# Four PSUM accumulators in the FFN stages, and an early layer-norm start of the second FFN

**Profile.** How to read it: one execution, slowest core, us unless ns; L and a number is a source line. 1 busy time by engine, 2 the same in 40 slices (tenths; PEclk the granted TensorE clock), 3 DMA queues, 4 the chain that set the end, 5 groups by cost and what they waited for, 6 DMA issues and landing times.

```text
span 4160.7 us, 53931 instructions; the slowest of 8 cores (4147.2 to 4160.7 us)
## 1 busy us (share of the span) xinstructions
PE 3674.0 (88%) x19856; PEld 1933.2 (46%) x19856; DVE 1719.7 (41%) x3040; ACT 813.3 (20%) x1306; POOL 237.1 (6%) x267
## 2 busy tenths in 40 slices
PE   5799788888899978889889988888898998889889
PEld 2355344444445534444444544444454553444444
DVE  6732233335672233333666223333366522333333
ACT  3311111121221111111222111111122211111111
POOL 1000000000100000000100000000010000100000
PEclk9899899999999989999999999999999998999999
DMA  4221334553200134445310122345431012344521
GB/s 151 91 76 41 111 112 147 176 182 123 92 1 36 43 124 132 152 154 170 137 66 6 41 97 86 128 156 173 167 127 36 11 46 102 97 132 162 181 93 71
DMA packets 113165, 440.10 MB, mean 106 GB/s; under 512 B 13552, under 2 KB 13552, under 8 KB 110864
## 3 DMA queue, kind: packets, MB, share of 16 engines
q1 hardware_dynamic: 84560, 333.75, 24.4%
q0 software_dynamic: 18560, 67.26, 4.6%
q10 hardware_dynamic: 9792, 35.66, 2.2%
HBM read 361.11 MB, written 75.50 MB: 105 GB/s over the span
## 4 chain that ended last, share of the span: by engine, by line
PE 77%; DVE 10%; DMA 5%; ACT 4%; issue 4%; DVEq 0%; ACTq 0%; POOL 0%; POOLq 0%; SPq 0%
PE psB L424 10%; PE psC L424 10%; PE psB L798 8%; PE psB L576 8%; PE psC L798 8%; PE psC L576 8%; PE psD L851 7%; PE psD L854 6%; PE psD L355 4%; PE psE L720 3%; DMA vr<-v_scr 3%; PE psF L547 2%; DVE yfml L788 2%; DVE y L764 2%; PE psD L774 2%
## 5 line engine op out<-in xcount | busy, mean ns | idle before, releaser
L729 ACT ACTIVATE e_sb<-psE,cbias 128x128 f32<-128x128 f32 x544 | 199.7, 367 | 1405.9 <-PE psE L720 1405.8
L851 PE MATMUL psD<-vr,ehb 128*128 128x512 bf16 x1088 | 430.0, 395 | 29.8 <-DMA vr<-v_scr 11.4
L798 PE MATMUL psB<-warena,yfml 128*128 128x512 bf16 x1536 | 348.3, 384 | 89.6 <-DVE yfml L788 89.6
L854 PE MATMUL psD<-vr,ehb 128*128 128x512 bf16 x1088 | 426.1, 392 | 0.0
L355 PE MATMUL psD<-ident_sb,xh 128*128 128x128 f32 x1536 | 225.7, 298 | 161.4 <-DVE xh L341 109.1
L825 POOL TENSOR_TENSOR x_sb<-x_sb,tmpo 128x512 f32<-128x512 f32 x128 | 162.3, 1268 | 3378.4 <-DVE tmpo L813 3378.4
L798 PE MATMUL psC<-warena,yfml 128*128 128x512 bf16 x1536 | 342.0, 379 | 0.0
L268 ACT ACTIVATE dump<-x_sb 128x1024 f32<-128x1024 f32 x189 | 199.6, 1056 | 661.4 <-DVE x_sb L436 323.2
L742 DVE CAST ehb<-e_sb 128x128 bf16<-128x128 f32 x544 | 126.4, 232 | 467.4 <-ACT e_sb L729 460.6
L576 PE MATMUL psB<-warena,xhi 128*128 128x512 bf16 x1024 | 305.2, 380 | 0.0
L576 PE MATMUL psC<-warena,xhi 128*128 128x512 bf16 x1024 | 304.6, 379 | 0.0
(11 more groups left out here) (116 smaller groups left out, 4636.8 us busy)
## 6 DMA issues: line engine op xcount, KB each, us to landing
vr<-v_scr SPq DMA_DIRECT2D x544, 512.0 KB, 4.6
v_scr<-vwl ACTq DMA_DIRECT2D x64, 512.0 KB, 2.6
y_out<-x_sb POOLq DMA_DIRECT2D x64, 512.0 KB, 2.9
x_sb<-x_in POOLq DMA_DIRECT2D x61, 512.0 KB, 3.8
warena<-wol_scr SPq DMA_DIRECT2D x8, 2048.0 KB, 13.5
warena<-wvl_scr SPq DMA_DIRECT2D x6, 2048.0 KB, 11.2
tmpo<-wo_t SPq DMA_DIRECT2D x8, 512.0 KB, 3.5
wol_scr<-warena SPq DMA_DIRECT2D x1, 4096.0 KB, 15.7
```

The source lines that it names most:

```text
L729: lambda e, esl=esl, es=es: e.activation(e_sb[:, es:es + 128], psE[:, esl:esl + 128], AF.Exp, bias=cbias[:, 0:1], scale=0.125),
L798: last = e.matmul(ps[:, 0:512], yfml[:, aoff + cc * 128: aoff + (cc + 1) * 128], warena[:, woff + cc * C + h * 512: woff + cc * C + (h + 1 ...
L851: e.matmul(pd[:, 0:512], ab[:, es:es + 128], vr[:, base + voff:base + voff + 512], start=(st and j == 0), stop=(sp and j == 2))
L854: e.matmul(pd[:, 512:1024], ab[:, es:es + 128], vr[:, base + voff + 512:base + voff + 1024], start=(st and j == 0), stop=(sp and j == 2))
```

**Old kernel.**

- time, median of 2 runs: 4159.13 us (4157.48 to 4160.79)
- the profiled execution: 4162.29 us, its slowest core's span 4160.7 us
- TensorE matmul busy: 3674.0 us (88%)
- VectorE busy: 1719.7 us (41%)
- ScalarE busy: 813.3 us (20%)
- mean granted TensorE clock, cores: 0.955 to 0.958
- chain that ended last: PE 77%, DVE 10%, DMA 5%, ACT 4%, issue 4%

**Reference program.**

```python
def _layernorm(x, axis=-1, eps=1e-5): ...           # (x - mean) / sqrt(var + eps)
def ffn(x, weight):
    return jnp.einsum('bsi,oi->bso', x, jnp.sign(weight))
def attn(h, W_basis, W_v, b_v, W_o, b_o):
    latent = h @ W_basis.T                          # R = 64
    v = h @ W_v.T + b_v                             # 16 heads of 64, one score matrix for all
    scores = causal(latent @ latent.T / sqrt(64))
    return softmax(scores) @ v @ W_o.T + b_o
x = x + 0.5 * ffn(_layernorm(x), W)                 # x: 32 x 2048 x 1024, f32
x = x + attn(_layernorm(x), ...)
x = x + 0.5 * ffn(_layernorm(x), W)
```

**Modification.** FFN tiles of even number accumulate in `psE` and `psF`, those of odd number in `psB` and `psC`, so that an accumulator is written again after two tiles. The waits on what these banks held before are set accordingly. `ln_apply` of FFN 2's tiles 0 and 1 is issued at pair 104 of the 136, and the statistics of tile 15, with the last group's finish, are issued after FFN 2's tile 0 and no longer ahead of FFN 2.

```diff
-        carry_accum = {0: None, 1: None}
+        carry_accum = {(0, 0): None, (1, 0): None,
+                       (0, 1): ev_bb[(1, 0)], (1, 1): ev_bb[(1, 1)]}
...
-                    for h, ps in ((0, psB), (1, psC)):
+                    par = ti % 2
+                    for h, ps in ((0, psE if par == 0 else psB),
+                                  (1, psF if par == 0 else psC)):
...
-                                   waits=[ehi, elo, evac_ev[h], ev_sign[7]], inc="T")
+                                   waits=[ehi, elo, evac_ev[(h, par)],
+                                          ev_sign[7]], inc="T")
...
-                                   lat_ev if ti else carry_evrz15], inc="T")
+                                   lat_ev if ti else
+                                   ffn_evac[(0, NT - 2, 1)]], inc="T")
...
+            pre_eva2 = {}
             for idx, (qi, ki) in enumerate(pairs):
                 emit_vin(idx + 4)
                 while pend_tail and pend_tail[0][0] <= idx:
                     pend_tail.pop(0)[1]()
+                if idx == 104:
+                    pre_eva2[0] = ln_apply(0, po_f2, finish_ffn2[0])
+                    pre_eva2[1] = ln_apply(1, po_f2, finish_ffn2[0])
                 emit_score(idx + 2)
...
             for _, fn in pend_tail:
                 fn()
-            emit_f2_stats(NT - 1)
...
             def store_hook(ti):
+                if ti == 0:
+                    emit_f2_stats(NT - 1)
...
-                            accum_carry=dict(outp_evac),
-                            tile_hook=store_hook)
+                            accum_carry={(0, 0): exp_ev[len(pairs) - 1],
+                                         (1, 0): evrz_ev[NT - 1],
+                                         (0, 1): outp_evac[0],
+                                         (1, 1): outp_evac[1]},
+                            tile_hook=store_hook, pre_eva=pre_eva2)
```

More of the change, by code:

```diff
@@ L431, in run_ffn @@
                         evm = S.op("tensor", fn,
-                                   waits=[ehi, elo, evac_ev[h], ev_sign[7]], inc="T")
+                                   waits=[ehi, elo, evac_ev[(h, par)],
+                                          ev_sign[7]], inc="T")
                         mm_ev[(ti, h)] = evm
[L434 to L442, removed]
+                        evac_ev[(h, par)] = S.op(
+                            "vector",
+                            lambda e, ti=ti, h=h, ps=ps:
+                            e.scalar_tensor_tensor(
+                                x_sb[:, ti * C + h * 512:ti * C + (h + 1) * 512],
+                                ps[:, 0:512], 0.5,
+                                x_sb[:, ti * C + h * 512:ti * C + (h + 1) * 512],
+                                ALU.mult, ALU.add),
+                            waits=[evm], inc="V")
+                        ffn_evac[(sub, ti, h)] = evac_ev[(h, par)]
                     if tile_hook is not None:
@@ L948, in build_program @@
                                1: (hilo2[(NT - 1, "hi")], hilo2[(NT - 1, "lo")])}
-            carry_accum = {0: ffn_evac[(2, NT - 1, 0)],
-                           1: ffn_evac[(2, NT - 1, 1)]}
+            carry_accum = {(0, 0): ffn_evac[(2, NT - 2, 0)],
+                           (1, 0): ffn_evac[(2, NT - 2, 1)],
+                           (0, 1): ffn_evac[(2, NT - 1, 0)],
+                           (1, 1): ffn_evac[(2, NT - 1, 1)]}
             carry_xin = dict(xin_tile)
```

**Forecast.** It took TensorE at each attention-to-FFN 2 handover to be bound by a serial chain on other engines. Four times 10.5 us gave 42 us, the clock's return set against tile 2's delay: 4116 us, 1.0% faster, range 4104 to 4130.

**After the run.** The kernel now needs 0.74% less time.

| | before | after |
|---|---|---|
| time, median | 4161.12 us (10 runs, lowest 4157.48) | 4133.79 us (11 runs, lowest 4128.39) |
| ratio, 95% interval | | 0.9926 (0.9915 to 0.9937) |
| span in the profile, mean of the 8 cores | 4156.0 us | 4124.9 us |

The change makes the kernel faster by about 31 us, 0.74%. Some executions were disturbed (a die at a lower clock): ratios and traces here leave such executions or such a die out, the medians do not, and the six undisturbed runs of after lie between 4128.39 and 4133.79 us, with a median of 4130.5 us.

A forecast was written before the change was run, and what follows sets the result against it.

The forecast's parts named there:

- The queue: Attention to FFN 2: eviction, tile 14's statistics (until 4019.4), tile 2's layer-norm (about 0.8), `xlo` (1.24) remain on VectorE, ending about 4021.5.
- The sum: At each handover from attention to FFN 2, the first matmul starts some 10.5 us earlier, four times: 42 us.
- The clock and the delay at tile 2: Start of FFN 2: a shorter gap may return about 1 us each time, set against tile 2's `xlo` delayed by moved statistics.
- The forecast's other way out: Moved work delays tile 2's `xlo`, early layer-norms upset pairs; each batch returns 10.5 us and about 1 more: 4163 us.
- VectorE's free time: In the last FFN 2 VectorE is busy 45.5 us of 115, so it has room for the moved statistics.
- The accumulators: The second pair in FFN is worth nearly nothing: TensorE waited 2.1 us in all for an eviction.
- The early layer-norms among the pairs: In attention's pairs they cost VectorE 1.6 us, where VectorE does not bound.

**Why the prediction was right in its mechanism and wrong in its size.**

**The main cause.** The kernel became 31 us faster because VectorE's in-order queue between the last output projection and FFN 2's first `xlo` (the low half of a tile, without which its matmuls cannot start) was cut: the gap between the last projection matmul and the first FFN 2 matmul fell from 15.5 to 6.5 us in each of four batches, 35.7 us together. Of this 3.6 us were given back inside the FFN stages behind the gaps. Both halves of the edit are needed: moving the statistics of tile 15 and the group's finish alone took the gap to 9.7 us (ratio 0.9963), normalizing tiles 0 and 1 early alone took it to 12.5 us (0.9983).

**The queue, right.** The prediction counted what stays on VectorE ahead of the first `xlo` (eviction, two passes over tile 14, one layer-norm, `xlo`) and put its end 5.2 us after the projection's. In the last handover of core 0 it came 4.9 us after, with VectorE without a pause in between.

**The sum, wrong.** The step that failed is "The first matmul thus starts some 10.5 us earlier, four times: 42 us". It took the start of the first matmul before, 4032.16, which has the third group of transposes (1.94 us) ahead of it, and set it against the end of `xlo` after, 4021.5, which has not. The prediction itself had said that those transposes are there in both versions. From like to like, end of `xlo` to end of `xlo`, the rows gave 4030.1 (4028.85 and 1.24) less 4021.5, 8.6 us, and 34 us for four. Measured were 8.9 us per handover (61.8 less 26.1, over four), in the last one 15.9 less 7.0.

**The clock and the delay at tile 2, wrong as a draw.** The prediction set about 1 us that a better clock would return each time against the delay of tile 2's `xlo`. The delay came: tile 2's first matmul followed tile 1's by 8.69 us instead of 7.78, which is 0.9 us, and 3.6 us in four batches. With the finish alone moved further back, behind tile 2, it was 7.78 again. The return did not come: tile 1's first matmul follows tile 0's by 8.8 us after the change and 8.6 before. The 30 us around the last handover of core 0 had their mean granted clock raised from 0.77 to 0.94, but the half-speed time that went had covered the waits and the transposes among them. By the clock records, as means over 8 cores and four handovers, it fell from 9.2 to 0.1 us between the projection and the last group of transposes, while from tile 0's first matmul to tile 1's it was 1.8 us before and 2.2 after. On core 0's last handover the first sixteen matmuls did get faster, 4.76 to 4.23 us; the mean of all cores shows no such gain.

The last transposes and the first matmuls of FFN 2 still run slow (1.94 us for eight transposes, 4.23 us for sixteen matmuls, against 0.87 and 3.45). The two durations of the transposes belong to the two levels of the clock, 1.2 and 2.4 GHz. The Trainium skill, "TensorE: Matmul & The Clock Gate", in "Part 1: The HAM clock gate", says that the throttled state is the default and activity releases it. The trace agrees with that: 1.94 us for the eight transposes after an idle time of 3.3 us, 0.87 for eight inside the busy FFN 2.

With both terms put right, 34.4 us less 3.6 is 31 us, so 4130 us against the 4161 of before. The predicted 4116 needed 42 us with nothing given back; the measured 4133.79 lies outside its range of 4104 to 4130. Some 12 us of the distance from 4116 to 4133.79 are these two terms; 2 us are the start, 4159 where the median of more runs of the kernel before is 4161; the rest, 3 to 4 us, lies between the median and 0.9926 of 4161, which is 4130. The forecast's other way out, a kernel no faster than before, was not near: each batch would have had to give back its whole gain, and gave back a tenth.

**VectorE's free time, half right.** The prediction said that VectorE has room for the moved work in FFN 2, from the average of the last FFN 2, 45.5 us busy of 115. The average did not protect tile 2: the finish holds VectorE from 4009.05 to 4012.3, of which 1.68 us is waiting for ScalarE, just when `xlo` of tile 2 is due. The wait is a load of ScalarE's table and the square root. The Trainium skill, "ScalarE: Activation LUTs", section "What ACT_TABLE_LOAD costs", gives about 1283 ns for the load itself; here it took 1.28 us, as this row of ScalarE in the changed kernel shows:

```profile
4010.54 1.28 ACT L303 ACT_TABLE_LOAD   x1 [15.12 <-DVE varv L299]
```

**The accumulators, right.** The second pair of accumulators was called worth nearly nothing, as TensorE had waited 2.1 us in all for an eviction. Without it the kernel took 0.9932 of the time before (0.9913 to 0.9952), with the same gap of 6.5 us and FFN stages of 914.5 us against 914.3.

**The early layer-norms among the pairs, right as far as can be seen.** They were to cost TensorE nothing there. Attention's pair stages took 2011.3 us against 2010.1, a difference below the spread between cores (a standard deviation of some 4 us).

**What to carry to other kernels.**

Where an in-order engine hands a stage over, list what stands in its queue between the last input and the first output that the bottleneck needs, and move what is not needed yet to behind it; both the work that can be done earlier and the work that can be done later count. When taking the gain from rows, measure between the same two events before and after. Moved work wants a place where the engine has slack in that very tile, and a round trip to another engine inside it costs more than its busy time. Here the 2.4 us of long passes alone did not delay the next tile, and with the 3.3 us of finish on top they delayed it by 0.9 us.

**What the runs showed of the hardware.**

A wait of TensorE can cost more than its length. With the statistics of tile 14, too, moved behind FFN 2's first tile, a wait of 3.2 us in the midst of FFN 2 was followed by a granted clock of 0.82 over the next 9.5 us on core 0, and the sixteen matmuls behind it, which take 3.45 us elsewhere, took 5.1. With a wait of 0.76 us at the same place in the full change they took 3.45. As means over 8 cores and four handovers, the time from tile 1 to tile 2 grew by 3.8 us against the kernel before (11.6 less 7.78), and the first half of tile 2 took 4.7 us instead of 3.45: 5.0 us in all. The full change, whose queue was shorter by the two passes of tile 14 (2.4 us), lost 0.9 us there.
